# Products of a zero tile on TensorE at places where it waits, in a one-core audio tower, and the second step's frames loaded first

**Profile.** How to read it: one execution, slowest core, us unless ns; L and a number is a source line. 1 busy time by engine, 2 the same in 40 slices (tenths; PEclk the granted TensorE clock), 3 DMA queues, 4 the chain that set the end, 5 groups by cost and what they waited for, 6 DMA issues and landing times.

```text
span 378.2 us, 7230 instructions
## 1 busy us (share of the span) xinstructions
PE 323.6 (86%) x2766; PEld 251.2 (66%) x2766; DVE 226.3 (60%) x577; ACT 179.5 (47%) x447; POOL 162.1 (43%) x171
## 2 busy tenths in 40 slices
PE   2599999999999999999997873019999999999980
PEld 1244445576666676777776762019999999999970
DVE  4142464446776788889996545407677668658330
ACT  2112223437475665656657132209567558557310
POOL 5000002031232337374759736820348459656633
PEclk9999999999999999999999556557999999999996
DMA  7787000000101012020102100048255455100002
GB/s 216 224 230 202 3 0 1 2 24 17 41 1 40 20 30 64 24 69 23 41 25 55 40 16 17 1 107 204 77 125 124 103 135 142 44 2 2 7 10 25
DMA packets 33148, 23.92 MB, mean 63 GB/s; under 512 B 13536, under 2 KB 31009, under 8 KB 32986
## 3 DMA queue, kind: packets, MB, share of 16 engines
q1 hardware_dynamic: 25946, 22.04, 21.8%
q0 software_dynamic: 7168, 1.43, 3.0%
HBM read 16.62 MB, written 11.08 MB: 73 GB/s over the span
## 4 chain that ended last, share of the span: by engine, by line
PE 74%; DVE 9%; POOL 7%; DMA 4%; issue 3%; ACT 1%; POOLq 1%; SPq 1%; ACTq 0%; DVEq 0%
PE acc L717 5%; PE acc L718 5%; PE acc L719 5%; PE acc L732 4%; PE acc L734 4%; PE acc L733 4%; PE acc L562 4%; PE acc L487 4%; PE acc L513 4%; PE acc L419 4%; PE acc L518 4%; DMA frames<-in_frames 3%; PE acc L636 3%; PE acc L551 2%; PE acc L493 2%
## 5 line engine op out<-in xcount | busy, mean ns | idle before, releaser
L1346 POOL DMA_INDIRECT out<-ye,tok x32 | 65.4, 2043 | 58.5 <-DVE ye L1268 52.4
L732 PE MATMUL acc<-wprh,hidh 128*100 128x192 f32 x192 | 49.0, 255 | 0.3 <-DVE hidl L1259 0.3
L733 PE MATMUL acc<-wprl,hidh 128*100 128x192 f32 x192 | 48.5, 252 | 0.0
L734 PE MATMUL acc<-wprh,hidl 128*100 128x192 f32 x192 | 48.4, 252 | 0.0
L1286 POOL TENSOR_SCALAR xp<-h,mv,rs 128x192 f32<-128x192 f32 x16 | 16.2, 1015 | 58.7 <-ACT rs L752 58.7
L1064 DVE TENSOR_TENSOR prod<-acc,hcoef 73x1536 f32<-73x1536 f32 x16 | 28.0, 1751 | 19.3 <-PE acc L513 19.3
L1326 POOL DMA_INDIRECT slots<-xl,atu x32 | 32.4, 1012 | 14.1 <-issue 8.5
L1296 POOL TENSOR_TENSOR kx<-kT,pack_ffn 128x800 f32<-128x800 f32 (+1 forms) x16 | 21.3, 1349 | 38.0 <-ACT kT L834 38.0
L717 PE MATMUL acc<-xeTh,wfch 96*128 96x400 f32 x96 | 34.1, 355 | 0.8 <-DVE xeTl L1233 0.8
L1259 DVE TENSOR_TENSOR hidl<-gelu,hidh 128x400 fp32r<-128x400 f32 x48 | 27.0, 573 | 12.7 <-ACT gelu L940 12.1
L718 PE MATMUL acc<-xeTl,wfch 96*128 96x400 f32 x96 | 33.6, 350 | 0.0
(11 more groups left out here) (191 smaller groups left out, 748.5 us busy)
## 6 DMA issues: line engine op xcount, KB each, us to landing
wfc<-in_c_fc SPq DMA_DIRECT2D x8, 576.0 KB, 4.8
wpr<-in_c_proj_e SPq DMA_DIRECT2D x8, 576.0 KB, 6.0
slots<-fill SPq DMA_DIRECT2D x8, 306.2 KB
xe<-slots SPq DMA_DIRECT2D x8, 306.2 KB
vd<-vtok SPq DMA_DIRECT2D x8, 204.0 KB, 2.8
vx<-vd SPq DMA_DIRECT2D x32, 39.8 KB
out<-base SPq DMA_DIRECT2D x64, 18.8 KB
pack_ffn<-in_ffn SPq DMA_DIRECT2D x1, 1054.5 KB, 12.5
```

The costliest lines, as they stand in the source:

```text
L732: mm(dst, hidh[:, m, qs], wprh[e % 2][:, m], start=m == 0, stop=False)
L733: mm(dst, hidh[:, m, qs], wprl[e % 2][:, m], start=False, stop=False)
L734: last = mm(dst, hidl[:, m, qs], wprh[e % 2][:, m], start=False, stop=m == MC - 1)
L1346: pool.indirect_dma_start(out, bass.IndirectOffsetOnAxis(ap=tok[e % 2][:, q:q + 1], axis=0), ye[e % 2][:, q], None, bounds_check=TOKENS - ...
```

**Timings so far.**

- median of 3 runs: 376.63 us (375.22 to 380.11)
- the profiled execution: 380.09 us
- its span, first to last instruction: 378.2 us
- TensorE products busy: 323.6 us, 2766 instructions
- TensorE weight loads busy: 251.2 us
- VectorE busy: 226.3 us
- ScalarE busy: 179.5 us
- GpSimd busy: 162.1 us
- mean granted TensorE clock: 0.929

**Computes.**

```python
# 1. token block: 25 frames of 100 samples a clip
power = |rfft(frames * window)|**2                  # 51 bins
mfcc  = log(power @ mel.T + 1e-6) @ dct.T           # 40 mels, 13 coefficients
h     = mfcc @ w_proj + b_proj                      # [64, 25, 192]
# 2. Hyena block on layernorm(h): a linear map and a 3 tap convolution give two gates and v, then
for i in range(2):
    v = v + softmax(xs[i]) * fft_conv(filter[i], v)
h = h + v + v @ W_out.T + b_out
# 3. transformer block on layernorm(h)
x = x + attention(layer_norm(x) * ln1_w)            # 12 heads of 16, causal
logits = (layer_norm(x) * ln2_w) @ w_g.T            # 8 experts, top 2, capacity 400 tokens each
x = x + combine(expert_e(dispatch(x)))              # gelu MLP 192 -> 768 -> 192 per expert
h = h + block(layernorm(h))
```

**Patch.** A tile `heat` of 128 x 512 in bf16 is set to zero on VectorE, ahead of all its other instructions. TensorE multiplies that tile with itself at places fixed in the program: `warm(bank, n)` gives n products of 128 columns into a bank of PSUM that is free at that place, 48 ahead of the first real one and 252 in rounds 3, 5, 6 and 13 to 17; 58 products of 512 columns stand between the last `slot` and the first transpose of the experts, 8 behind it. Nothing reads these products. TensorE waits first for `heat`. The frames of tile 1 get a transfer of their own (`in_next`), issued ahead of `pack_row`, so that `spec(1)` waits for that one alone and `spec(2)` for the rest.

```diff
--- before.py
+++ after.py
@@ -160,6 +160,7 @@
         wprh = [sb("wprh0", [128, MC, D], F32R)]
         wprl = [sb("wprl0", [128, MC, D], F32R)]
         epsc = sb("epsc", [128, 2])
+        heat = sb("heat", [128, 512], BF16)
         fill = sb("fill", [SR, SQ, ROW])
 
         def two(name, shape, dt=F32):
@@ -307,7 +308,7 @@
         pyT, pao = acc[0:DC, 7], acc[:, 0, 0:SUB * D]
         pxlT, pg, ppos = acc[0:DC, 6], acc[:, 1, 0:SUB * E], acc[:, 0, 0:SUB * E]
 
-        for name in ("in_tok", "in_frames", "in_lin", "in_hyena", "in_ffn", "in_exp0", "in_exp1", "filled", "stored0",
+        for name in ("in_tok", "heat", "in_next", "in_frames", "in_lin", "in_hyena", "in_ffn", "in_exp0", "in_exp1", "filled", "stored0",
                      "stored1", "scattered0", "scattered1", "scattered2", "in_slots0", "in_slots1", "added", "ones",
                      "zeroed", "cleared", "padded", "vd", "vx0", "vx1", "cstep", "tokc", "tokT", "tokTs", "gram", "gramx",
                      "grams", "wc", "wstep", "wconv", "dec", "decb", "fil", "filT", "nstep", "hb", "hc", "hcoef", "spec",
@@ -345,10 +346,11 @@
 
             load(pack["tok"][:], a["tok"], "in_tok")
             load(frames[:, 0:N], a["frames"][:, 0:N], "in_tok")
+            load(frames[:, N:2 * N], a["frames"][:, N:2 * N], "in_next")
             load(pack["row"][:], a["row"], "in_lin")
             load(pack["lin"][:], a["lin"], "in_lin")
             load(pack["hyena"][:], a["hyena"], "in_hyena")
-            load(frames[:, N:], a["frames"][:, N:], "in_frames")
+            load(frames[:, 2 * N:], a["frames"][:, 2 * N:], "in_frames")
             load(pack["ffn"][:], a["ffn"], "in_ffn")
 
             sp.wait_ge(S["zeroed"], 2)
@@ -409,6 +411,13 @@
         def _(pe):
             mm, tr = pe.matmul, pe.transpose
 
+            def warm(bank, n):
+
+                for _ in range(n):
+                    mm(PB[bank][:, 0:128], heat[:, 0:128], heat[:, 0:128], start=True, stop=True)
+
+            pe.wait_ge(S["heat"], 1)
+            warm(0, 48)
             pe.wait_ge(S["in_tok"], 16 * 2)
             pe.wait_ge(S["ones"], 2)
 
@@ -421,6 +430,8 @@
 
             def spec(i):
                 if i == 1:
+                    pe.wait_ge(S["in_next"], 16)
+                if i == 2:
                     pe.wait_ge(S["in_frames"], 16)
                 mm(pspec, dft[:], frames[:, i * N:(i + 1) * N], start=True, stop=True).then_inc(S["spec"], 1)
 
@@ -665,32 +676,49 @@
             for j in range(NT + LANES - 1):
                 if ok(j - 4): var_(j - 4)
                 if ok(j - 6): o(j - 6)
+                if j == 16: warm(2, 43)
+                if j == 17: warm(2, 34)
                 if ok(j - 10): pos(j - 10)
+                if j == 3: warm(1, 17)
+                if j == 5: warm(0, 17)
                 if ok(j - 3): mel(j - 3)
+                if j == 15: warm(1, 10)
                 if ok(j - 8): yT_(j - 8)
                 if ok(j - 5): y0(j - 5)
                 if j == 3: gram_()
                 if j == 4: filT()
                 if ok(j - 4): tok_(j - 4)
                 if j == 1: tokT_()
+                if j == 14: warm(1, 14)
                 if ok(j - 7): s(j - 7)
                 if ok(j - 2): spec(j - 2)
+                if j == 3: warm(1, 9)
                 if ok(j - 3): c3_(j - 3)
                 if ok(j - 4): pv_(j - 4)
+                if j == 16: warm(1, 10)
                 if ok(j - 9): xlT_(j - 9)
+                if j == 15: warm(1, 5)
                 if ok(j - 8): ao(j - 8)
+                if j == 6: warm(2, 4)
                 if ok(j - 5): f1(j - 5)
+                if j == 16: warm(1, 13)
                 if ok(j - 9): g(j - 9)
                 if ok(j - 4): xT(j - 4)
+                if j == 13: warm(4, 6)
                 if ok(j - 6): aT_(j - 6)
                 if ok(j - 7): pT_(j - 7)
+                if j == 5: warm(0, 8)
                 if ok(j - 5): y1(j - 5)
                 if j == 4: hc()
                 if ok(j - 6): qk2(j - 6)
+                if j == 3: warm(1, 23)
                 if ok(j - 3): quad_(j - 3)
+                if j == 13: warm(0, 4)
                 if ok(j - 6): qk(j - 6)
+                if j == 14: warm(2, 17)
                 if ok(j - 7): yy(j - 7)
                 if j == 3: wc()
+                if j == 5: warm(4, 18)
                 if ok(j - 5): vT_(j - 5)
                 if ok(j - 6): vv(j - 6)
                 if ok(j - 4): f0(j - 4)
@@ -735,7 +763,11 @@
                     last.then_inc(S["pr"], 1)
 
             pe.wait_ge(S["slot"], NT)
+            for _ in range(58):
+                mm(PB[2], heat[:, 0:128], heat[:], start=True, stop=True)
             e_xT(0)
+            for _ in range(8):
+                mm(PB[2], heat[:, 0:128], heat[:], start=True, stop=True)
             for e in range(E):
                 e_fc(e)
                 if e + 1 < E:
@@ -953,6 +985,7 @@
                     last = ve.bn_aggr(dst[:, s], stat[:, n, s])
                 last.then_inc(S[f"st{n}"], 1)
 
+            ve.memset(heat[:], 0.0).then_inc(S["heat"], 1)
             ve.memset(epsc[:, 0:1], EPS)
             ve.memset(epsc[:, 1:2], 1e-6)
             ve.memset(vT_all[DC:DC + 1], 1.0)
```

**Predicted.** TensorE at half clock was taken to bound the front, GpSimd the drain's end. From 380.09 us, 29.4 (front), 6.0 (drain) and 0.9 (experts) leave 343.8 profiled, 340.3 as median; 342 was taken, own range 335 to 349, over all cases 334 to 360.

**Effect.** The edit saved 6.7% of the run time.

353.73 us, median of 4 runs (350.45 to 359.66), beside 378.37 us before (375.22 to 380.39): a ratio of 0.933, 95% interval 0.920 to 0.946. The forecast was 342 in a range of 334 to 360. The profiled execution took 355.69 us.

What follows compares the result with a forecast made beforehand.

Steps and rivals of the forecast that it cites:

- the clock, read against the page: From the start to about 79 us TensorE ran at 1.2 GHz, though the page shows 1.00; equal products differ by 1.95.
- the sizes of the front: Start to round 7: faster rounds bring round 7 to 51.2 us instead of 80.6, 29.4 us gained, bounds 24 to 33.
- The VectorE chain of round 5: Round 5: a chain through VectorE that slow TensorE hid, 10.9 us, makes the round 12.3 us where it was 18.2.
- the likeliest case: Whole kernel: the forecast itself, 342 us with its own range of 335 to 349, chance 0.6.
- the clock doesn't hold: Front rival, chance 0.2: clock comes late or falls again in round 5 at waits; 3 to 16 us lost, 345 to 360.
- the drain, 6.0 us forecast: Rounds 13 to 17: 5.4 us from GpSimd's waits plus 0.6 from a held-up COPY; 0 to 8.2 us.
- GpSimd would stay full: Drain: its waits of 4.14 and 1.26 us before `slot` of tiles 5 and 6 go, 5.4 us gained if the clock holds.
- the experts, 0.9 us: Start of the experts: the cold start to 259.6 us goes, 0.8 us of it at `e_xT`; 0.9 us gained in all.
- The slower rival: Whole kernel, chance 0.05: zero products don't raise the clock, so wide and narrow fills cost time; about 399 us.

Runs made afterwards that it cites:

- split load alone: Changed kernel without any products of zeros, keeping only the split load of the frames and the zeroing of the unused tile: 374.83 us beside 379.75 before.
- fills alone: Changed kernel with all fills, but the frames loaded as before the change, so the second step waits for the long transfer: 366.61 us beside 380.02 before.
- 38 fills: Changed kernel with 38 more narrow fills in round 4 (10, 10, 10 and 8, into bank 2): 352.5 us beside 380.02 before.
- front alone: Changed kernel with only the split load and the fills at the start and in rounds 3, 5 and 6, none wide: 358.3 us beside 379.75 before.
- drain alone: Changed kernel with the old frames load and no fills at the start or in rounds 3, 5 and 6, all from round 13 on: 380.01 us beside 379.75.

**Why the prediction was right or wrong.**

**Right: the clock, read against the page.** That TensorE ran at the slow rate for the first 78 us, though the page showed full clock, carries the gain but for the 4 us of the load. The first products after 48 fills are fast, and nothing else in the change could make them so (split load alone: as slow as before).

**Right: the sizes of the front, where the clock held.** Forecast were rounds 4 to 7 at 16.3, 23.9, 36.2 and 51.2 us. The run in which the clock held has them at 15.8, 23.5, 35.5 and 50.1. The VectorE chain of round 5 was the right new bound: in that run line 529 starts 0.06 us behind VectorE's product both times, at 25.51 and 31.72 us.

**Wrong step: the likeliest case.** I gave 0.6 to a clock that holds. In the changed kernel's profile it didn't: round 4 lasted 11.8 us and not 7.6, round 5 13.9 and not 12.3, and round 7 began at 55.7 and not 51.2. Of the 9 profiles with the split load and all front fills on 128 rows, it held through the ramp in 2, was down for 3.5 us in 1, and for 10 to 24 us in 6, with round 7 at 55.7 to 60.6 us. The measured time lies in the rival "the clock doesn't hold" (345 to 360), but my reason for it was wrong too. I looked for waits, in round 5. The fall at 18 us came with TensorE busy for 4.00 of 4 us, at the end of `wc` and the start of round 4, where some 3 of the last 5 us go to products that use 1 or 15 rows, or 25 or 40 columns. Shown are that products on 15 rows don't raise the clock where the same ones on 128 rows do, and that it falls with no idle time. That thin products are what lets it fall is a conclusion from these two, made more likely by the fall's fixed place in round 4 (fills alone, above) and by the 38 fills: with them there was no fall in round 4 in either profile, without them there was in 6 of 7. It isn't proved by an edit of those products themselves. Why the same program falls in one execution and not in the next stays open.

**Wrong term: the drain, 6.0 us forecast.** From the last tile's scores to `xe` the profiles of kernels with drain fills on 128 rows have 41.7 to 45.7 us, beside 44.3 before and 44.1 for the front alone: a gain of -1.4 to +2.6 us, 0.6 in the mean of ten (the -1.4 is the kernel whose 70 wide fills overran `xe`). The failed step is that GpSimd would stay full: its waits for `slot`, 5.4 us before and put at nothing, were 4.6 us in the changed kernel and 2.5 to 5.7 in these ten. The clock, on which the 5.4 us hung, did hold at the `kx` wait and then fell twice, and in the second dip the fills themselves stood ahead of the last `pos`. What else I had not in view is what was late next. The faster TensorE ran into gaps of 0.3 to 1.2 us in the last tile's line 632, 1.6 to 2.5 us in all in eleven profiles; before the change TensorE was so slow that it reached those products only behind GpSimd's scatters. Where the clock was up at the end, a second hold appears ahead of the last `slot`, on VectorE; its timeline in the kernel with 70 wide fills:

```profile
209.87 0.19 DVE L1213 TENSOR_TENSOR junk<-acc,oh 128x32 f32<-128x32 f32 x1 [3.45 <-remote]
```

`pos` had ended at 205.9 us. The kernel with the drain alone has the same hold, 3.45 us, and with the clock up for most of its drain it gained no more either (44.1 us). No experiment separates what holds VectorE there; it stays open.

**Small, and off in a way that hides it: the experts, 0.9 us.** Where the clock was up at `xe` it was 1.5 us; in the changed kernel as profiled -0.2, because the 58 fills ended 2.3 us early and the 8 behind the transpose ran slow. I had placed those 8 in the wait for `xeTl`; at the slow rate they took 3.1 us of a place for about 1.

**The slower rival, sized.** Zero products that don't raise the clock: 399 us forecast. The fills on 15 rows are that case, but for their wide fills, most of which ran fast: 12.1 us of the forecast's loss were for slow wide ones and 10 for the narrow ones, and the medians are 10.1 us apart. That is near the second part, and partly luck: of the 5.5 us by which the spans of the two profiles differ, the front has 2.4 and not 5. Slower by 2.6%: zero data isn't the risk, thin products are.

**What to carry to other kernels.**

Test the page's clock in a stretch before its first change against the length of one and the same product early and late; here a factor of 1.95 was worth some 21 us of the front. Fills on 128 rows raised the clock and fills on 15 did not (sizes between weren't tried), and what has to be bridged is, by all signs, not only idle time but also stretches of thin products. A set of fills sized at full clock costs twice as much where the clock has fallen, and then it can stand on the path. When a drain gets faster on one engine, look at the issue gaps next, and at what the other engines do at that time, GpSimd's indirect DMAs first.

**What the runs showed of the hardware.**

- 48 zero products of 128 x 128 by 128 columns raised the clock before the last of them; 48 on 15 rows did not.
- The clock fell from full to half with TensorE 100% busy by the profile (14 to 18 us: 4.00 of 4 us).
- One program's clock differs between executions: down from 18.0 to 31.7 us, from 18.3 to 42.2 us, or not at all; the times of the changed kernel spread over 11 us, 3%.
- 48 small products 20 ns apart got gaps of 0.3 to 1.2 us where GpSimd's indirect DMAs ran, and only there; the last gap ended 0.7 to 0.9 us behind the last of these DMAs in all 13 profiles that have such gaps, whatever stood ahead. The size of the stores at that time made no difference.
